# A decoder layer on eight cores: centred values by a product, feature-major head variances, whole-tile cross scores, and Exp behind the transposes

### Which function is being tuned?

```python
# x, ctx: (64, 64, 256); everything float32
Q, K, V = einsum('bsh,nhd->bnsd', x, W_Q), ... W_K, ... W_V      # 16 heads of 16
Q, K = rotated and scaled by position (K by 1/scale)
ret = einsum('bnsd,bntd->bnst', Q, K) * decay[head, s - t]       # lower triangle
Y = einsum('bnst,bntv->bnsv', ret, V)
Yn = (Y - mean16(Y)) / sqrt(var16(Y) + 1e-5) * gn_weight + gn_bias   # per token and head
G = x @ W_G
x = layernorm(x + (G * sigmoid(G) * Yn) @ W_O)

q = x @ Wq.T                       # 32 heads of 8
k, v = ctx @ Wk.T, ctx @ Wv.T      # 8 groups of 8, each for 4 heads
attn = softmax(q k.T / sqrt(8))
x = layernorm(x + (attn v) @ Wfc.T + bfc)

w1_q, w2_q = sign(w) * (abs(w) >= 0.7 * mean(abs(w)))            # ternary weights
x = layernorm(x + gelu(x @ w1_q.T + b1) @ w2_q.T + b2)           # 256 -> 1024 -> 256
```

### What does the change do?

- Value weights: the per-head mean is removed by multiplying the transposed weights with a constant matrix (identity minus head mean) on TensorE; ScalarE takes the high part from PSUM and VectorE the low part.
- Head variances: one product with a 128x128 mean matrix gives them in the layout of the values; ScalarE computes the inverse root as Ln and Exp. The Newton rounds, the transposes and the spreading product are gone.
- Softmax: the scores of a whole tile fill four PSUM banks and are released together; the shifted scores are transposed before Exp, which reads PSUM and writes the transposed probabilities, four pieces per tile. The transposes alternate between two banks, the value product has one bank, the out products another. The reciprocal remains one VectorE operation, now in `normalize`.
- GpSimd takes over the gate's products with the norm's weight and bias, the layernorm's added epsilon, and one of the two comparisons of the ternary weights (`at_least`); VectorE takes the zeroing of `vx_bd` and `gelu_low`. ScalarE loses the two Sign passes.
- Cross values come from the unsplit context. The hidden layer's output product is in two halves, with block 1's transposes between them, and each hidden quarter has its own buffer. ScalarE's tables are loaded at named places.

```diff
+    head_mean = (p[:, None] // HD == p[None, :] // HD).astype(f) / f(HD)
+    centre = np.eye(P, dtype=f) - head_mean
...
+            def centred_values():
+                landed(eng, "centre_in")
+                landed(eng, "v_in")
+                for kc in range(KC):
+                    for mc in range(KC):
+                        mm = eng.matmul(big[:, 2, kc, mc * P:(mc + 1) * P], v_raw[:, mc, kc * P:(kc + 1) * P],
+                                        centre[:, :], start=True, stop=True)
+                mm.then_inc(S["vc"], 1)
...
             def values(n):
                 done(eng, "xTl", n)
                 if n == 1:
                     done(eng, "k_terms", n)
-                eng.wait_ge(S["w_lo"], 3)
+                eng.wait_ge(S["wv_lo"], 1)
...
             def variances(n):
+                landed(eng, "mean_in")
                 done(eng, "sqd", n)
                 done(eng, "gp", n)
...
+                eng.matmul(banks[n][0].rearrange("p c n -> p (c n)"), head_mean[:, :],
+                           y_b[n][:, :, :].rearrange("p c n -> p (c n)"), start=True, stop=True).then_inc(S["var"], 1)
...
-                                           [(a[n][:, kc, toks].bitcast(F32), kv_raw[:, 1, kc, :])
-                                            for a in (cT_lo, cT_hi) for kc in range(KC)])
+                                           [(cT_in[n][:, kc, toks], kv_raw[:, 1, kc, :]) for kc in range(KC)])
...
-            def cross_scores(n, t, half):
+                project(WXQ, T_hi[n], T_lo[n], banks[0][1] if n == 0 else row_bank, "xq")
+            def cross_scores(n, t):
+                i = TP * n + t
                 done(eng, "qx", n)
                 done(eng, "kx_sb", n)
-                if t == 1:
-                    part_done(eng, "xd", n, half)
-                elif n == 1:
-                    part_done(eng, "xd", 0, 2 + half)
+                if i == 0:
+                    done(eng, "kx_sb", 1)
+                    eng.wait_ge(S["vbd"], 1)
                 else:
-                    done(eng, ("kx_sb", "vbd")[half], 1 - half)
+                    eng.wait_ge(S["xd"], 2 * i)
                 for c in range(KC):
-                    for b in range(2):
-                        for r in (2 * half, 2 * half + 1):
+                    for r in range(4):
+                        for b in range(2):
                             rows, tok = slice(32 * r, 32 * r + 32), (BS // TP * t + b) * SEQ
                             mm = eng.matmul(big[b * SEQ:(b + 1) * SEQ, r, c, :], qx[n][rows, c, tok:tok + SEQ],
                                             kx[n][rows, c, 2 * t + b, :, :].rearrange("p j s -> p (j s)"),
                                             start=True, stop=True)
                 mm.then_inc(S["xs"], 1)
...
+            def shift_transposes(n, t, r):
+                i = TP * n + t
+                landed(eng, "ident_in")
+                eng.wait_ge(S["xd"], 2 * i + r // 2 + 1)
+                if 4 * i + r >= 2:
+                    eng.wait_ge(S["xp"], 4 * i + r - 1)
+                else:
+                    done(eng, "qx", 0)
+                flat = e_sb[i % 2].rearrange("p h s -> p (h s)")
+                for q in range(4):
+                    mm = eng.transpose(turn_bank[r % 2][:, q // 2, q % 2 * P:(q % 2 + 1) * P],
+                                       flat[:, (4 * r + q) * P:(4 * r + q + 1) * P], ident[:, :])
                 mm.then_inc(S["xt"], 1)
...
-            def hidden_out(n):
+            def hidden_out(n, half):
                 eng.wait_ge(S["w_quant2"], 1)
                 if n == 0:
...
+                    eng.wait_ge(S["xp"], 4 * NB * TP)
+                else:
+                    eng.wait_ge(S["od"], NB * TP)
+                    done(eng, "x2Tl", 1)
+                for t in range(TP):
+                    for u in (2 * half, 2 * half + 1):
+                        eng.wait_ge(S[("hs", "hs1")[n]], u + 1)
+                        for fc in (2 * u, 2 * u + 1):
+                            for a in (h_lo, h_hi):
+                                mm = eng.matmul(banks[n][t][:, 0, :], a[:, fc, t * P:(t + 1) * P], w2q[:, fc, :],
+                                                start=(fc == 0 and a is h_lo), stop=(fc == FC - 1 and a is h_hi))
+                    if half == 1:
                         mm.then_inc(S["fo"], 1)
...
+            centred_values()
             query_key(1, WQ)
             values(0)
+            gate_inputs(0)
             ret_scores(0)
-            gate_inputs(0)
+            values(1)
             gate_inputs(1)
             ret_values(0)
             ret_scores(1)
-            values(1)
             variances(0)
             ret_values(1)
-            rstd_rows(0)
             ctx_keys(0)
-            rstd_spread(0)
             variances(1)
             ctx_keys(1)
+            ctx_values()
+            weight_means()
             ret_out(0)
-            ctx_values()
+            value_spread()
             x1_transposes(0)
-            rstd_rows(1)
-            weight_means()
-            rstd_spread(1)
+            ret_out(1)
             cross_queries(0)
-            value_spread()
-            cross_scores(0, 0, 0)
-            cross_scores(0, 0, 1)
-            ret_out(1)
-            prob_transposes(0, 0, 0)
-            cross_scores(0, 1, 0)
-            prob_transposes(0, 0, 1)
-            cross_scores(0, 1, 1)
+            cross_scores(0, 0)
             x1_transposes(1)
+            shift_transposes(0, 0, 0)
+            shift_transposes(0, 0, 1)
+            cross_queries(1)
+            cross_scores(0, 1)
+            shift_transposes(0, 0, 2)
+            shift_transposes(0, 0, 3)
...
-            hidden_out(0)
+            hidden_out(0, 0)
             x2_transposes(1)
+            hidden_out(0, 1)
             feed_forward(1, 0)
             feed_forward(1, 1)
             feed_forward(1, 2)
             feed_forward(1, 3)
-            hidden_out(1)
+            hidden_out(1, 0)
+            hidden_out(1, 1)
...
+            def value_weight_high():
+                eng.wait_ge(S["vc"], 1)
+                copy(w_hi[:, WV, :, :], big[:, 2, :, :]).then_inc(S["wv_hi"], 1)
...
+            def weight_sizes(k):
                 raw, o = ((w1_raw, w1q), (w2_raw, w2q))[k]
                 landed(eng, ("w1_in", "w2_in")[k])
...
+                eng.activation(o[:, :, :].rearrange("p a b -> p (a b)"), raw, ACT.Abs, accum_out=abs_sum[:, k:k + 1])\
+                   .then_inc(S["w_abs"], 1)
+            def head_logs(n):
+                done(eng, "var", n)
+                eng.wait_ge(S["w_zero"], 2)
+                eng.activation(y_rstd[n][:, :, :], banks[n][0][:, :, :], ACT.Ln, bias=attn_eps[:, 0:1])\
+                   .then_inc(S["vl"], 1)
+            def head_rstd(n):
+                done(eng, "vl", n)
+                eng.activation(y_rstd[n][:, :, :], y_rstd[n][:, :, :], ACT.Exp, scale=-0.5).then_inc(S["vr"], 1)
...
+                o = banks[0][1] if n == 0 else row_bank
+                copy(qx[n][:, :, :], o[:, :, :]).then_inc(S["qx"], 1)
+            def exponent(n, t, r):
+                i = TP * n + t
+                eng.wait_ge(S["xt"], 4 * i + r + 1)
+                if r == 0 and i >= 2:
+                    eng.wait_ge(S["pv"], i - 1)
+                eng.activation(pT[i % 2][:, r, :, :, :].rearrange("p a b c -> p (a b c)"),
+                               turn_bank[r % 2].rearrange("p a b -> p (a b)"), ACT.Exp, scale=float(XD) ** -0.5)\
+                   .then_inc(S["xp"], 1)
...
+            def value_weight_low():
+                eng.wait_ge(S["wv_hi"], 1)
+                eng.tensor_tensor(w_lo[:, WV, :, :], big[:, 2, :, :], w_hi[:, WV, :, :], ALU.subtract)\
+                   .then_inc(S["wv_lo"], 1)
...
             def normed(n):
-                done(eng, "rx", n)
+                done(eng, "vr", n)
                 done(eng, "yg", n)
+                eng.tensor_tensor(y_g[n][:, :, :], y_g[n][:, :, :], y_rstd[n][:, :, :], ALU.mult).then_inc(S["yr"], 1)
+                done(eng, "yr", n)
                 done(eng, "gate_bd", n)
-                eng.tensor_tensor(y_g[n][:, :, :], y_g[n][:, :, :], banks[n][0][:, :, :], ALU.mult)\
-                   .then_inc(S["yr"], 1)
-                done(eng, "yr", n)
                 eng.tensor_tensor(y_g[n][:, :, :], y_g[n][:, :, :], gate[n][:, :, :], ALU.add).then_inc(S["z"], 1)
...
             def ternary(k):
                 raw, o = ((w1_raw, w1q), (w2_raw, w2q))[k]
                 o = o[:, :, :].rearrange("p a b -> p (a b)")
-                eng.wait_ge(S["w_thr"], 1)
-                eng.scalar_tensor_tensor(out=o, in0=raw, scalar=thr[:, k:k + 1], in1=o,
-                                         op0=ALU.is_ge, op1=ALU.mult).then_inc(S[f"w_quant{k + 1}"], 1)
+                eng.wait_ge(S["w_thr"], 2)
+                eng.wait_ge(S["w_top"], k + 1)
+                eng.scalar_tensor_tensor(out=o, in0=raw, scalar=below[:, k:k + 1], in1=o,
```

(109 more changed lines are left out.)

395 lines of the change are left out of this document (144 added, 251 removed).

### What did one profiled run look like?

The page is one execution under the profiler, slowest core; times in us unless marked ns, Lnnn a source line. Parts: engine busy times, 40 slices in busy tenths (PEclk is TensorE's granted clock), DMA queues, the critical chain, the costliest instruction groups (busy, mean ns, idle before and its releaser), DMA issues.

```text
span 120.8 us, 3182 instructions; the slowest of 8 cores (117.7 to 120.8 us)
## 1 busy us (share of the span) xinstructions
PE 89.8 (74%) x1352; PEld 78.0 (65%) x1352; DVE 90.2 (75%) x168; ACT 62.7 (52%) x96; POOL 32.3 (27%) x40
## 2 busy tenths in 40 slices
PE   0099800799866799987896977899957989959910
PEld 0099700789765699984584765676835979949910
DVE  0249999987199586673987999999964995566791
ACT  4432066676969678047406763644717895018200
POOL 8400598034030000300008400000030078940240
PEclk9999995579999999999859999999999999999995
DMA  1989999960000000000000000000000000000005
GB/s 39 246 268 292 293 310 310 308 205 5 5 3 8 5 0 0 0 5 0 0 0 0 5 0 0 5 0 0 5 0 5 0 5 0 0 0 0 8 0 174
DMA packets 7086, 7.59 MB, mean 63 GB/s; under 512 B 1664, under 2 KB 6144, under 8 KB 7072
## 3 DMA queue, kind: packets, MB, share of 16 engines
q1 hardware_dynamic: 6800, 7.13, 19.6%
q10 hardware_dynamic: 272, 0.26, 0.6%
HBM read 6.86 MB, written 0.52 MB: 61 GB/s over the span
## 4 chain that ended last, share of the span: by engine, by line
PE 49%; DVE 23%; ACT 11%; issue 7%; DMA 6%; SPq 1%; POOL 1%; POOLq 0%; DVEq 0%; ACTq 0%
PE pair L427 7%; PE pair L540 7%; PE pair L476 6%; PE big L284 6%; DMA xT_in<-in_xt 6%; DVE gate_w L989 4%; PE pair L297 4%; ACT heads_b L612 4%; PE big L458 3%; PE big L297 2%; DVE v_mean L847 2%; PE pair L284 2%; PE pair L355 2%; DVE heads_b L859 2%; DVE w2q L1006 2%
## 5 line engine op out<-in xcount | busy, mean ns | idle before, releaser
L1171 POOL TENSOR_TENSOR rstd<-rstd,minus_half 128x1 f32<-128x1 f32 x12 | 6.6, 580 | 56.9 <-DVE rstd L959 56.9
L612 ACT ACTIVATE heads_b<-pair 128x1024 f32<-128x1024 f32 x8 | 8.2, 1025 | 12.8 <-PE pair L476 12.8
L975 DVE TENSOR_REDUCE e_max<-big 128x16 f32<-128x1024 f32 x8 | 9.8, 1221 | 3.1 <-PE big L458 3.0
L476 PE MATMUL pair<-ident,heads_a 128*128 128x128 f32 x64 | 9.0, 285 | 3.4 <-DVE gate_w L994 1.2
L476 PEld LDWEIGHTS pair<-ident,heads_a 128*128 128x128 f32 x64 | 7.4, 148 | 6.0 <-issue 4.4
L728 ACT ACTIVATE heads_a<-heads_a 128x1024 f32<-128x1024 f32 x8 | 8.4, 1055 | 4.8 <-DVE heads_a L983 4.8
L983 DVE TENSOR_TENSOR heads_a<-big,e_max 128x1024 f32<-128x1024 f32 x8 | 9.8, 1223 | 0.2
L458 PE MATMUL big<-v_kx,gate 32*64 32x256 f32 x128 | 8.7, 387 | 1.3 <-ACT vx_bd L612 1.3
L540 PE MATMUL pair<-w2q,w_lo 128*128 128x256 f32 x32 | 8.1, 291 | 0.0
L540 PE MATMUL pair<-w2q,w_hi 128*128 128x256 f32 x32 | 7.8, 282 | 0.0
L284 PE MATMUL pair<-w_hi,T_lo 128*128 128x256 f32 x8 | 2.3, 378 | 7.3 <-DVE w_lo L854 7.3
(11 more groups left out here) (150 smaller groups left out, 277.3 us busy)
## 6 DMA issues: line engine op xcount, KB each, us to landing
w_raw<-in_w SPq DMA_DIRECT2D x2, 1024.0 KB, 11.6
xT_in<-in_xt SPq DMA_DIRECT2D x2, 256.0 KB, 5.4
decay<-in_c_decay SPq DMA_DIRECT2D x1, 512.0 KB, 9.1
cT_in<-in_ct SPq DMA_DIRECT2D x2, 256.0 KB, 7.4
x_in<-in_x SPq DMA_DIRECT2D x2, 256.0 KB, 7.9
out<-x_b SPq DMA_DIRECT2D x4, 128.0 KB, 1.8
heads_a<-in_wqk ACTq DMA_DIRECT2D x1, 256.0 KB, 4.7
heads_a<-in_wqk SPq DMA_DIRECT2D x1, 256.0 KB, 6.4
```

What stands on the lines that cost most here:

```text
L476: mm = eng.transpose(banks[n][r][:, q // 2, q % 2 * P:(q % 2 + 1) * P], flat[:, at:at + P], ident[:, :])
L612: return eng.activation(o, a, ACT.Copy)
L975: eng.tensor_reduce(e_max[n][:, heads], score_rows(half), AX.X, ALU.max).then_inc(S["xm"], 1)
L1171: eng.tensor_tensor(r, r, minus_half[:, 0:1], ALU.pow).then_inc(S[f"po{k}"], 1)
```

### What were the times without the change?

| what | value |
|---|---|
| time, median of 3 runs | 123.18 us |
| profiled execution: span of the slowest core | 120.8 us |
| spans of the 8 cores | 117.7 to 120.8 us |
| mean granted TensorE clock, die 0 and die 1 | 0.942, 0.940 |
| busy: TensorE / its weight load | 89.8 us (74%) / 78.0 us (65%) |
| busy: VectorE | 90.2 us (75%) |
| busy: ScalarE | 62.7 us (52%) |
| busy: GpSimd | 32.3 us (27%) |
| chain that ended last, by engine | PE 49%, DVE 23%, ACT 11%, issue 7%, DMA 6% |

### Faster or slower?

Slower: a run takes 5.1% more time than it did.

| what | before | after |
|---|---|---|
| time, median of 4 runs | 123.29 us | 129.87 us |
| ratio of the times, 95% interval | | 1.051 [1.043, 1.059] |
| profiled execution: span of the slowest core | 120.8 us | 129.4 us |
| spans of the 8 cores | 117.7 to 120.8 us | 125.0 to 129.4 us |
| mean granted TensorE clock of the cores | 0.934 to 0.954 | 0.891 to 0.903 |

The kernel became 5% slower. From the page of the kernel after (its slowest core, 4): busy times, then the 40 slices, 3.24 us each.

A forecast was written before the change was run, and what follows sets the result against it. Bounds: the start, where TensorE waits for VectorE, and the cross attention, where VectorE is nearly always busy. -6.0 - 1.6 - 1.5 - 2.5 + 2.2 + 2.5 - 1.8 = -8.7, so 114.5 us; 8 in 10 between 108.5 and 120.0.

The forecast's parts named there:

- the comparison on GpSimd: GpSimd's comparison of 2048 columns, ahead of the first layernorm's power: takes about 5 us and slows VectorE, +2.5 us.
- the tail: At the end: block 1's transposed high and low parts hide behind the hidden product's second half, hidden low parts leave GpSimd, -1.8 us.
- the centred value weights: At the start: TensorE's 7.3 us wait for their low part shrinks to about 1.3 us exposed, -6.0 us.
- the head norm: Newton rounds, transposes and spreading product become one product and two ScalarE passes: -1.5 us, partly lost to VectorE's decay products.
- The cross values' product: This product, 3.52 us in the chain, loses half its work: -1.6 us.
- The prediction's own way to be slower: GpSimd at twice the rate or more delays gate and norm, holds VectorE; banks serialise TensorE and ScalarE: 126 us; slower by over 2%: 0.06.
- norms that fill VectorE's wait: Block 1's norms and the first ternary pass fill VectorE's wait ahead of the first scores: -2.5 us.
- whole-tile scores: In the softmax, scores released together make VectorE wait for both halves between the first two tiles, 1.09 us each: +2.2 us.

### Why was the prediction wrong?

Forecast were 114.5 us, between 108.5 and 120.0, and faster with 0.86; measured were 129.87 us against 123.29, a ratio of 1.051 [1.043, 1.059].

**The main cause.** The new order of the work makes TensorE wait in long pieces: 5.9 us for the first layernorm, whose power stands on GpSimd behind a comparison of 7.17 us, and 2.4 and 2.3 us for low parts of the hidden layer that stand on VectorE behind block 1's norm. Behind such waits the granted clock falls to 1.2 GHz (0.59 of full speed on average from 52 to 58 us, 0.57 from 63 to 71, 0.51 from 112 to 115), and products take up to twice as long: the out product behind the comparison 3.50 us instead of 1.89. With products that nobody reads put into these waits, and the order of the work unchanged, the kernel took 124.31 us instead of 129.87, so 5.6 us hung on the clock. The Trainium skill says the same of another kernel, in TensorE: Matmul & The Clock Gate, HAM oscillation: a wait between bursts of products lets the engine's clock drop, and the next burst starts at half rate. This trace agrees, 3.50 against 1.89 us.

**How much of the loss is the clock's is open.** The filled kernel took 1.2 us more than the kernel before beside it (123.09), but it ran at mean clocks of 0.967 to 0.982, and the kernel before at about 0.94. The kernel before runs at half clock in places too, and it was not run with its waits filled. Two of these places stand in its chain: the value product behind its wait of 7.3 us took 2.90 us, where the kernel after needs 1.66, and block 1's out product of the retention 3.31 us on the timeline instead of 1.89. If these 2.7 us came back as well, the change would cost about 3.9 us at full clock, and 2.7 of the 6.6 us lost would be the clock's; this is an estimate, and no run shows it.

**The steps that failed.** The sum put the comparison on GpSimd at +2.5 and the tail at -1.8, and it had no term for the clock. The clock stood in the profile of before: its slices fall to 5, 5 and 7 from within the wait of 7.3 us that the change was to remove, and the mean was 0.94.

The same by stage; forecast are the terms of the sum where their work stood before, measured are the slowest core of after against that of before, and the medians of the eight cores.

| stage | forecast | measured, slowest cores | measured, medians |
|---|---|---|---|
| start to block 0's out product of the retention | -7.5 | -2.2 | -4.4 |
| to the first row maximum | +0.9 | +8.8 | +8.7 |
| softmax, to block 1's out product of the cross attention | -0.3 | -4.4 | -3.0 |
| to the end | -1.8 | +6.4 | +6.4 |
| sum | -8.7 | +8.6 | +7.7 |

**The start, -6.0 forecast for the centred value weights, and -1.5 for the head norm: nearly right.** TensorE's wait of 7.3 us for the weights is gone, and the value product starts at 16.3 us instead of 21.9. By the medians 4.4 us reach block 0's out product. The cross values' product and the weight means, 1.9 us in the chain, now stand ahead of it instead of behind it, so the same work is done about 6.3 us earlier, against 7.5 forecast. The cross values' product itself fell from 3.52 to 1.73 us, and -1.6 was forecast for it. Some of the rest may be lost to a stop: on every core TensorE now stands still for 2.4 to 4.1 us at no semaphore, after 46 of the 64 products of block 1's scores; before, such stops took at most 1.7 us. In part they come from the loads: with the later loads held back until the squares this stop shrank to at most 1.6 us, and one of 1.5 to 3.6 us appeared farther on, where the loads then ran. Besides, ScalarE takes the absolute values of the second ternary weight (1.9 us) just ahead of block 0's squares (29.2 us), and the table load of 1.28 us follows; how much of the start hangs on that was not tried by itself.

**The comparison on GpSimd, forecast 5 us and +2.5 in the sum: the step that failed in the middle.** It takes 7.17 us. The forecast scaled a subtraction of 512 columns at 2.5 ns a column; this instruction does two operations, a comparison and a subtraction, and takes 3.5 ns a column. More than its duration was wrong: it lies in front of an instruction of 0.25 us that TensorE's next work hangs on. The moments are ready at 46.6 us, the added epsilon ahead of the power starts at 51.1, 4.5 us late. With the comparison and the ternary pass on VectorE behind the first norms, the first row maximum came 8 us earlier, and in that run's profiled execution (124.30 us) the cores ended 6 us earlier; its other executions took 126.8 to 128.6 us. The prediction's own way to be slower, GpSimd taking twice its rate or more, holding VectorE, and shared banks serialising TensorE and ScalarE, came near in one part: the norm was delayed by GpSimd. But GpSimd took 1.4 times the forecast's duration, not twice, the time went beyond the 126 us named there, and the clock had no part in it.

**The softmax, -2.5 for norms that fill VectorE's wait and +2.2 for whole-tile scores: the first failed, the second was right.** Maximum and shift cost what they did (1.21 and 1.22 us). The stage is shorter because VectorE has less to do in it, 33.0 us instead of 38.3: block 1's norm and the first ternary pass now come ahead of the first maximum. There they brought nothing. In the stage ahead of the first maximum VectorE works 12.1 us instead of 6.3 and is idle 7.8 us instead of 4.8, since it waits for GpSimd and for TensorE first; the two differences make up the 8.8 us. The price of whole-tile scores came: VectorE's wait for the second tile's scores is 3.1 us in one piece, where before it was 0.9 in two; the 2.2 more are what the sum had. With the waits filled and the clock held it was 1.75 us.

**The tail, -1.8 forecast, +6.4 measured: the step that failed most.** The sum took 0.61 and 0.70 us of block 1's high and low parts as hidden and looked no farther. VectorE's new list puts the first hidden low part behind block 1's moments and the others behind block 1's norm; TensorE waits 2.39 and 2.30 us, and then runs at half clock, 0.42 us a product instead of 0.28. With the low parts ahead of the norm these waits went away and the last stage fell from 27.6 to 24.4 us, still 3.2 more than before; the time fell only to 126.61 us. What stays comes in good part from halving the hidden product, as the traces read; the halving was not undone by itself. Before, all of it ran while block 1's norm was worked out, 4.0 us in the chain. Now only its first half does, and then block 1's transposes wait for the norm. With both delays moved this is, on core 0:

```profile
98.74 0.44 PE L270 MATMUL pair<-ident,x_in 128*128 128x128 f32 x2 [2.40 <-DVE x_in L913]
```

The second half behind this wait ran at half clock again. With the waits of the kernel after filled and the clock at full from 106 to 115 us the tail still took 25.1 us on the slowest core, against 21.2 before, so about 3.9 us of the 6.4 are the order's and 2.5 the clock's.

**What remains of the order alone.** With the comparison behind the first norms and the low parts ahead of block 1's norm the kernel took 125.89 us. Its cores ended at 117 to 120.5 us with a mean clock of 0.94 and more, and at 122 and 124 with 0.88, in one and the same execution. With the waits of its softmax filled as well it took 121.99 us, 1.6% [0.7, 2.5] less than the kernel before, whose own waits stayed empty. By the medians of its cores the start is then 4.8 us shorter than before and the softmax 2.0, but the way to the first row maximum is 2.2 us longer and the tail 3.2. The gain of the start arrives; the two stages whose waits the sum left out take most of it back.

### What carries over to other kernels?

Price a wait of TensorE with the products behind it at half clock, not only with its own length; where a change moves work into a list, look which small instruction on the way to TensorE will stand behind it, and let long work of no hurry go last (this comparison ended at 51 us, and TensorE first used its weights at 95). On several cores the slowest decides: a wait that costs the clock on some cores only is paid nearly every time. Before two traces are laid side by side by stage, look which work changed its stage, and take more than one core: the slowest core alone showed 2.2 us of a gain that was 4.4 by the medians.

### What did the runs show of the hardware?

- GpSimd took 7.17 us for 128x2048 float32 with a comparison and a subtraction in one instruction (3.5 ns a column), and VectorE 2.35 us for a pass over the same columns with two tensors read. The Trainium skill, GPSIMD Engine Reference, 4.1 Engine selection, has operations of one input on GpSimd at roughly line rate; the trace differs, three times VectorE's time, and the measurement decides.
- While the comparison ran, one VectorE product of 128x512 took 2.46 us instead of 0.69, and the next one, also of two tensors in SBUF, took 0.69 us though the comparison ran on for another 1.3 us. In the other direction, GpSimd's operation on two columns took 2.27 us instead of 0.25 while VectorE's pass of 2.35 us ran. The Trainium skill, SBUF — State Buffer, SBUF: two separate sides, has a GpSimd operation and a VectorE operation with two inputs in SBUF exclude each other, the later one blocked for the whole instruction of the other. The second case agrees (2.27 against 2.35 us); the first doesn't, since the product ended at 49.0 us and the comparison at 51.0.
- TensorE stops within runs of small products with no semaphore to wait for, at the same counts in the kernel after and in the one with the loads held back (46 of 64, 107 of 128): 0.2 to 1.7 us with little traffic, and up to 4.1 us where the stop begins while loads run.
- A float32 product of 128x128 by 128x256 is two recorded passes and took 0.44 us at full clock; I had sized it at about half of that.
